# Reciprocal deviations of three branch inputs computed on ScalarE instead of GpSimd, with new step orders on every engine

### What is the reference?

```python
x = x + _layernorm(_L0_attn_ref(_layernorm(x), ...))  # "l0": state-space scan with cumprod and cumsum, D=256, N=64
x = x + _layernorm(_L0_ffn_ref(_layernorm(x), ...))   # "f0": x W^T + b and a correction of rank 32
x = x + _layernorm(_L1_attn_ref(_layernorm(x), ...))  # "a": attention over 1024 rows, softmax, output projection
x = x + _layernorm(_L1_ffn_ref(_layernorm(x), ...))   # "f1": ternary 256->1024, relu squared, ternary 1024->256
# _layernorm(x) = (x - mean(x)) / sqrt(var(x) + 1e-5)
```

### Which lines change?

The deviation of the inputs of f0, a and f1 is computed on ScalarE, in new steps `f0_xrs`, `a_xrs` and `f1_xrs`, each an ln and an exp over a pair of tiles. GpSimd keeps the deviations that go with a mean (the input of l0, the output of f1). The orders of all engines' lists are new. In the diff below the lists of TensorE, and those of STEPS and LAST of VectorE and SyncE, are left out; they shift steps by a few places. On VectorE in STEPS, for instance, `l0_stat.0` now comes after `scores.0`, and `a_lo.0` and `f1_lo.0` come earlier.

```diff
 ACT_FIRST = steps("""
-    l0_hi.0 l0_hi.1 ssm_T.0 pr_sums.0 w_hi.0 l0_hi.2 l0_hi.3 fc_sums.0 l0_proj.0 lin.0 l0_proj.1 abs.0
-    softplus_A.0 exp.0 ln.0 qk.0 ct.0 wo_scale.0 dA.0 u_T.0 v_T.0 l0_out.0 l0_yrs.0 l0_out.1 w_hi.1 l0_out.2
-    l0_yrs.1 l0_yrs.2 f0_hi.0 u_fast.0 l0_out.3 l0_yrs.3 fc_T.0 w_hi.2 f0_hi.1 fc_T.1 f0_hi.2 pr_T.0 w_hi.3
-    f0_hi.3 pr_T.1 f0_out.0 pr_scales.0 f0_yrs.0 f0_out.1 f0_yrs.1 f0_out.2 f0_yrs.2 a_hi.0 f0_out.3 u_sum.0
-    a_hi.1 w_hi.4 f0_yrs.3 a_hi.2 a_hi.3 G.0 G.1 V.0 V.1
+    l0_hi.0 softplus_A.0 l0_hi.1 l0_hi.2 pr_sums.0 ssm_T.0 l0_hi.3 w_hi.0 fc_sums.0 l0_proj.0 l0_proj.1
+    wo_scale.0 abs.0 exp.0 ln.0 lin.0 qk.0 u_T.0 ct.0 dA.0 l0_out.0 v_T.0 w_hi.1 l0_yrs.0 u_fast.0 l0_out.1
+    w_hi.2 l0_yrs.1 fc_T.0 l0_out.2 f0_xrs.0 f0_hi.0 l0_yrs.2 f0_xrs.1 l0_out.3 w_hi.3 l0_yrs.3 f0_hi.1 fc_T.1
+    f0_xrs.2 f0_hi.2 f0_xrs.3 w_hi.4 pr_T.0 f0_out.0 f0_hi.3 f0_yrs.0 f0_out.1 pr_T.1 a_xrs.0 f0_yrs.1 f0_out.2
+    a_hi.0 f0_yrs.2 pr_scales.0 f0_out.3 a_xrs.1 f0_yrs.3 a_hi.1 a_xrs.2 a_hi.2 u_sum.0 a_xrs.3 a_hi.3 G.0 G.1
+    V.0 V.1
 """)
 ACT_STEPS = steps("""
-    scores.0 p_hi.0 scores.1 l0_hi.0 l0_hi.1 p_hi.1 l0_hi.2 scores.2 p_hi.2 pv.0 l0_hi.3 scores.3 pv.1 p_hi.3
-    l0_proj.0 scores.4 p_hi.4 l0_proj.1 abs.0 exp.0 ln.0 wo.0 a_yrs.0 dA.0 pv.2 ct.0 scores.5 p_hi.5 scores.6
-    pv.3 p_hi.6 pv.4 f1_hi.0 wo.1 a_yrs.1 scores.7 p_hi.7 pv.5 l0_out.0 l0_yrs.0 l0_out.1 l0_yrs.1 f1_hi.1 wo.2
-    f0_hi.0 a_yrs.2 l0_out.2 l0_yrs.2 l0_out.3 f0_hi.1 l0_yrs.3 pv.6 pv.7 f0_hi.2 low.0 f1_hi.2 wo.3 f0_out.0
-    a_yrs.3 f0_out.1 f0_yrs.0 f0_hi.3 fc.0 f1_hi.3 sq.0 f0_yrs.1 sq_hi.0 fc.1 f0_out.2 fc.2 f0_yrs.2 low.1 sq.2
-    f0_out.3 sq_hi.1 f0_yrs.3 fc.3 sq_hi.2 fc.4 a_hi.0 sq_hi.3 fc.5 sq.4 sq_hi.4 fc.6 sq_hi.5 fc.7 sq.6 sq_hi.6
-    sq_hi.7 a_hi.1 a_hi.2 a_hi.3 f1_norm_y.0 G.0 f1_norm_y.1 G.1 V.0 f1_norm_y.2 V.1 f1_norm_y.3
+    scores.0 p_hi.0 l0_hi.0 scores.1 l0_hi.1 p_hi.1 scores.2 p_hi.2 l0_hi.2 l0_hi.3 scores.3 pv.0 pv.1 p_hi.3
+    l0_proj.0 scores.4 p_hi.4 l0_proj.1 abs.0 exp.0 ln.0 wo.0 a_yrs.0 dA.0 ct.0 pv.2 f1_xrs.0 scores.5 f1_hi.0
+    pv.3 scores.6 p_hi.5 pv.4 wo.1 p_hi.6 scores.7 a_yrs.1 p_hi.7 pv.5 l0_out.0 l0_yrs.0 l0_out.1 f1_xrs.1
+    l0_yrs.1 wo.2 f0_xrs.0 f0_hi.0 f1_hi.1 a_yrs.2 f0_xrs.1 l0_out.2 pv.6 l0_yrs.2 f0_hi.1 l0_out.3 f1_xrs.2
+    l0_yrs.3 f1_hi.2 pv.7 f0_out.0 f0_xrs.2 f0_yrs.0 low.0 f0_hi.2 wo.3 f0_xrs.3 a_yrs.3 f0_out.1 f0_hi.3
+    f0_yrs.1 f1_xrs.3 fc.0 f1_hi.3 sq.0 fc.1 sq_hi.0 a_xrs.0 f0_out.2 sq_hi.1 a_hi.0 low.1 fc.2 f0_yrs.2 sq.2
+    f0_out.3 fc.3 sq_hi.2 fc.4 sq_hi.3 fc.5 sq.4 f0_yrs.3 sq_hi.4 fc.6 sq_hi.5 fc.7 sq.6 sq_hi.6 sq_hi.7 a_xrs.1
+    a_hi.1 a_xrs.2 a_hi.2 a_xrs.3 a_hi.3 f1_norm_y.0 G.0 G.1 f1_norm_y.1 V.0 V.1 f1_norm_y.2 f1_norm_y.3
 """)
 ACT_LAST = steps("""
-    scores.0 p_hi.0 scores.1 p_hi.1 scores.2 p_hi.2 scores.3 pv.0 scores.4 pv.1 p_hi.3 p_hi.4 wo.0 scores.5
-    a_yrs.0 pv.2 p_hi.5 f1_hi.0 scores.6 p_hi.6 pv.3 scores.7 pv.4 wo.1 a_yrs.1 pv.5 p_hi.7 f1_hi.1 wo.2 a_yrs.2
-    pv.6 f1_hi.2 pv.7 low.0 wo.3 a_yrs.3 f1_hi.3 fc.0 fc.1 sq.0 sq_hi.0 fc.2 low.1 sq_hi.1 sq.2 fc.3 sq_hi.2
-    fc.4 sq_hi.3 fc.5 sq.4 sq_hi.4 fc.6 sq_hi.5 fc.7 sq.6 sq_hi.6 sq_hi.7 f1_norm_y.0 f1_norm_y.1 f1_norm_y.2
-    f1_norm_y.3
+    scores.0 p_hi.0 scores.1 p_hi.1 scores.2 pv.0 p_hi.2 scores.3 p_hi.3 scores.4 pv.1 wo.0 a_yrs.0 p_hi.4
+    scores.5 f1_xrs.0 p_hi.5 f1_hi.0 pv.2 scores.6 p_hi.6 pv.3 wo.1 pv.4 a_yrs.1 scores.7 pv.5 f1_xrs.1 p_hi.7
+    f1_hi.1 wo.2 a_yrs.2 pv.6 pv.7 f1_xrs.2 low.0 f1_hi.2 wo.3 a_yrs.3 f1_xrs.3 f1_hi.3 fc.0 fc.1 sq.0 sq_hi.0
+    sq_hi.1 low.1 fc.2 sq.2 fc.3 sq_hi.2 fc.4 sq_hi.3 fc.5 sq.4 sq_hi.4 fc.6 sq_hi.5 fc.7 sq.6 sq_hi.6 sq_hi.7
+    f1_norm_y.0 f1_norm_y.1 f1_norm_y.2 f1_norm_y.3
 """)
 DVE_FIRST = steps("""
-    l0_stat.0 l0_stat.1 ssm_norm.0 l0_stat.2 take.0 l0_lo.0 l0_lo.1 l0_stat.3 v_norm.0 l0_lo.2 w_lo.0 l0_lo.3
-    b_center.0 pr_scale.0 o_center.0 lin_center.0 A_coef.0 delta.0 cum.0 biggest.0 fc_scale.0 num.0 rden.0
-    u_gate.0 z.0 wo_center.0 s.0 w.0 big_diag.0 xs.0 fc_sign.0 l0_res.0 f0_stat.0 scales.0 l0_res.1 f0_lo.0
-    pr_sign.0 f0_stat.1 l0_res.2 f0_stat.2 w_lo.1 l0_res.3 f0_lo.1 f0_stat.3 f0_lo.2 u_parts.0 f0_lo.3 f0_res.0
-    a_stat.0 w_lo.2 f0_res.1 w_lo.3 a_stat.1 f0_res.2 a_lo.0 v_parts.0 a_stat.2 f0_res.3 h_bound.0 a_stat.3
-    h_one.0 a_lo.1 a_lo.2 a_lo.3 w_lo.4 h_scale.0 G.0 G.1 V.0 V.1
+    l0_stat.0 l0_stat.1 l0_stat.2 l0_stat.3 ssm_norm.0 take.0 l0_lo.0 l0_lo.1 l0_lo.2 l0_lo.3 o_center.0 w_lo.0
+    A_coef.0 v_norm.0 fc_scale.0 pr_scale.0 u_gate.0 b_center.0 delta.0 cum.0 lin_center.0 wo_center.0 rden.0
+    num.0 biggest.0 z.0 big_diag.0 s.0 w.0 xs.0 scales.0 fc_sign.0 l0_res.0 pr_sign.0 f0_stat.0 l0_res.1
+    f0_stat.1 f0_lo.0 l0_res.2 v_parts.0 w_lo.1 f0_stat.2 f0_lo.1 l0_res.3 f0_stat.3 f0_lo.2 u_parts.0 f0_lo.3
+    f0_res.0 a_stat.0 w_lo.2 f0_res.1 a_stat.1 f0_res.2 a_stat.2 a_lo.0 f0_res.3 a_lo.1 a_stat.3 a_lo.2 a_lo.3
+    h_bound.0 w_lo.3 h_one.0 w_lo.4 h_scale.0 G.0 G.1 V.0 V.1
...
 POOL_FIRST = steps("""
-    l0_stat.0 l0_stat.1 l0_stat.2 l0_stat.3 pr_below.0 den.0 fc_below.0 f0_stat.0 f0_stat.1 f0_stat.2 f0_stat.3
-    a_stat.0 a_stat.1 a_stat.2 a_stat.3
+    l0_stat.0 l0_stat.1 l0_stat.2 l0_stat.3 pr_below.0 den.0 fc_below.0
 """)
 POOL_STEPS = steps("""
-    keep.0 l0_stat.0 l0_stat.1 l0_stat.2 l0_stat.3 den.0 f1_stat.0 f1_stat.1 f0_stat.0 f0_stat.1 f0_stat.2
-    f1_stat.2 f0_stat.3 f1_stat.3 sq.1 a_stat.0 a_stat.1 sq.3 sq.5 a_stat.2 sq.7 a_stat.3 f1_ystat.0 f1_add.0
-    f1_ystat.1 f1_ystat.2 f1_add.1 f1_add.2 f1_ystat.3 f1_add.3
+    keep.0 l0_stat.0 l0_stat.1 l0_stat.2 l0_stat.3 den.0 sq.1 sq.3 sq.5 sq.7 f1_ystat.0 f1_add.0 f1_ystat.1
+    f1_add.1 f1_ystat.2 f1_ystat.3 f1_add.2 f1_add.3
 """)
 POOL_LAST = steps("""
-    f1_stat.0 f1_stat.1 f1_stat.2 f1_stat.3 sq.1 sq.3 keep.0 sq.5 sq.7 f1_ystat.0 f1_ystat.1 f1_add.0 f1_ystat.2
-    f1_add.1 f1_ystat.3 f1_add.2 f1_add.3
+    sq.1 keep.0 sq.3 sq.5 sq.7 f1_ystat.0 f1_ystat.1 f1_add.0 f1_ystat.2 f1_add.1 f1_ystat.3 f1_add.2 f1_add.3
 """)
 SP_FIRST = steps("""
-    w_ssm.0 w_pr.0 w_small.0 w_fc.0 l0_tr.0 l0_tr.1 l0_tr.2 w_wo.0 l0_tr.3 w_lin.0 w_vo.0 w_qk.0 f0_tr.0 f0_tr.1
+    w_vo.0 w_ssm.0 w_pr.0 w_fc.0 w_small.0 l0_tr.0 l0_tr.1 l0_tr.2 l0_tr.3 w_qk.0 w_wo.0 w_lin.0 f0_tr.0 f0_tr.1
     f0_tr.2 f0_tr.3 a_tr.0 a_tr.1 a_tr.2 a_tr.3 load.0
 """)
...
 FRONT_ONLY = ("load", "w_ssm", "w_wo", "w_small", "w_lin", "w_qk", "w_vo", "w_fc", "w_pr", "abs", "exp", "ln", "delta", "cum", "dA", "ct", "num", "den", "rden", "z", "s", "w", "xs",
-              "a_stat", "a_norm", "a_xT", "a_hi", "a_lo", "a_tr", "G", "V")
+              "a_stat", "a_norm", "a_xT", "a_hi", "a_lo", "a_tr", "a_xrs", "G", "V")
 
 
 def in_front(s):
@@ -956,6 +955,8 @@
                     powers(step[:2] + "y", F_bank(s), xn_f, j)
                 if step in ("l0_yrs", "f0_yrs", "a_yrs"):
                     rstd(b, step[:-4] + "y", j)
+                if step in ("f0_xrs", "a_xrs", "f1_xrs"):
+                    rstd(b, step[:-4], j)
                 if step == "f1_xT":
                     act.wait_ge(T_full, b * NT + T_USE[s] + 1)
                     act.activation(xT_b[:, j, HI], kd(T_bank(s)), ACT.Copy) \
@@ -1539,8 +1540,8 @@
 
             def run(b, s):
                 step, j = s
-                if step in ("l0_stat", "f0_stat", "a_stat"):
-                    rstd(b, step[:-5], j)
+                if step == "l0_stat":
+                    rstd(b, "l0", j)
                 if step == "den":
                     pool.wait_ge(ct_ready, b + 1)
                     pool.tensor_tensor(den[:, :], ct[:, :], ssm_eps[:, 0:1].broadcast_to([P, H]), ALU.add) \
@@ -1549,8 +1550,6 @@
 
                     pool.wait_ge(rstd_ready["l0"], b * 4 + 4)
                     pool.tensor_tensor(m_keep[:, :], nm["l0"][:, :], neg_one[:, :], ALU.mult).then_inc(mean_kept, 1)
-                if step == "f1_stat":
-                    rstd(b, "f1", j)
                 if step == "f1_ystat":
                     rstd(b, step[:-6] + "y", j)
                 if step == "sq":
```

More of the change, by code:

```diff
@@ L36 @@
 PE_FIRST = steps("""
-    ssm_T.0 lin.0 l0_proj.0 l0_proj.1 qk.0 u_T.0 v_T.0 big_T.0 u_fast.0 l0_out.0 l0_out.1 big_B.0 l0_out.2
-    fc_T.0 l0_out.3 fc_T.1 pr_T.0 f0_out.0 pr_T.1 pr_scales.0 f0_out.1 u_sum.0 f0_out.2 f0_out.3 h_T.0 h_B.0 G.0
-    G.1 V.0 V.1
+    ssm_T.0 lin.0 l0_proj.0 l0_proj.1 qk.0 u_T.0 v_T.0 big_T.0 u_fast.0 big_B.0 l0_out.0 l0_out.1 fc_T.0
+    l0_out.2 fc_T.1 l0_out.3 pr_T.0 f0_out.0 pr_T.1 f0_out.1 pr_scales.0 f0_out.2 u_sum.0 f0_out.3 h_T.0 h_B.0
+    G.0 G.1 V.0 V.1
 """)
 PE_STEPS = steps("""
-    scores.0 scores.1 scores.2 scores.3 pv.0 scores.4 pv.1 l0_proj.0 scores.5 l0_proj.1 wo.0 pv.2 scores.6 pv.3
+    scores.0 scores.1 scores.2 pv.0 scores.3 scores.4 pv.1 l0_proj.0 scores.5 l0_proj.1 scores.6 wo.0 pv.2 pv.3
     scores.7 pv.4 wo.1 pv.5 l0_out.0 l0_out.1 wo.2 l0_out.2 pv.6 l0_out.3 pv.7 f0_out.0 low.0 wo.3 f0_out.1 fc.0
```

(25 more changed lines are left out.)

### What does the profiler show before the change?

How to read it: one execution, slowest core, us unless ns; L and a number is a source line. 1 busy time by engine, 2 the same in 40 slices (tenths; PEclk the granted TensorE clock), 3 DMA queues, 4 the chain that set the end, 5 groups by cost and what they waited for, 6 DMA issues and landing times.

```text
span 534.9 us, 9080 instructions
## 1 busy us (share of the span) xinstructions
PE 458.3 (86%) x2940; PEld 302.5 (57%) x2940; DVE 430.6 (81%) x1014; ACT 369.3 (69%) x805; POOL 177.4 (33%) x284
## 2 busy tenths in 40 slices
PE   2429846899899999899899998998999999988892
PEld 1115632556675586466775674666855865675372
DVE  7698982797998976989999967989999767666562
ACT  5634952479679955877789935896799556664962
POOL 3562240110043646301335644110435450001346
PEclk9965686999989999999899999999999999999998
DMA  7600425096374042484442152853740416474102
GB/s 266 176 1 0 61 45 133 0 153 126 59 138 80 1 93 106 111 164 82 94 83 55 20 137 78 161 113 59 137 78 0 78 39 138 79 122 77 20 1 78
DMA packets 139637, 46.05 MB, mean 86 GB/s; under 512 B 135677, under 2 KB 135870, under 8 KB 139358
## 3 DMA queue, kind: packets, MB, share of 16 engines
q1 hardware_dynamic: 139614, 45.77, 40.7%
HBM read 8.00 MB, written 4.19 MB: 23 GB/s over the span
## 4 chain that ended last, share of the span: by engine, by line
PE 42%; DVE 27%; ACT 11%; issue 8%; DMA 8%; POOL 2%; SPq 0%; POOLq 0%; DVEq 0%; ACTq 0%
PE ps_S L636 18%; PE ps_T L636 11%; PE ps_T L757 4%; DVE nmax L1442 4%; PE ps_F L636 4%; DMA xT_f<-xn_f 3%; DVE xn_f L1311 3%; DVE pre L1372 2%; DMA xT_b<-xn_b 2%; PE ps_T L761 2%; PE ps_F L698 2%; DVE st_l L1282 2%; ACT pr L1019 2%; ACT r L1029 2%; DVE xn_b L1319 1%
## 5 line engine op out<-in xcount | busy, mean ns | idle before, releaser
L636 PE MATMUL ps_S<-xT_a,gT 128*128 128x512 f16 x384 | 86.9, 379 | 5.9 <-ACT pr L979 5.9
L636 PE MATMUL ps_S<-xT_b,t_fc 128*128 128x512 f16 x256 | 65.8, 378 | 2.5 <-DVE tT L1438 2.1
L636 PEld LDWEIGHTS ps_S<-xT_a,gT 128*128 128x128 f16 x384 | 36.8, 98 | 49.1 <-ACT pr L979 8.2
L757 PE MATMUL ps_T<-vv,pT 128*128 128x256 f16 x512 | 61.2, 273 | 2.0 <-DVE on L1453 1.0
L636 PE MATMUL ps_T<-t_pr,r 128*128 128x256 f16 x512 | 57.1, 273 | 2.1 <-DVE r L1469 2.1
L757 PEld LDWEIGHTS ps_T<-vv,pT 128*128 128x128 f16 x512 | 49.5, 98 | 13.5 <-DVE on L1453 1.9
L636 PEld LDWEIGHTS ps_T<-t_pr,r 128*128 128x128 f16 x512 | 49.8, 98 | 9.6 <-DVE r L1469 2.9
L1526 POOL TENSOR_TENSOR ve_f<-power_f,ln_eps 128x2 f32<-128x2 f32 x32 | 9.2, 287 | 134.8 <-DVE xn_b L1319 89.6
L979 ACT ACTIVATE pr<-ps_S,nmax,c_qk 128x1024 f32<-128x1024 f32 x32 | 38.4, 1199 | 17.4 <-DVE nmax L1445 16.8
L1427 DVE TENSOR_TENSOR p_part<-pr,p_part 128x1024 f16<-128x1024 f32 x32 | 38.8, 1212 | 5.6 <-ACT p_part L986 5.6
L636 PEld LDWEIGHTS ps_S<-xT_b,t_fc 128*128 128x128 f16 x256 | 24.2, 97 | 32.6 <-issue 2.8
(11 more groups left out here) (253 smaller groups left out, 1041.8 us busy)
## 6 DMA issues: line engine op xcount, KB each, us to landing
xin<-in_x SPq DMA_DIRECT2D x8, 512.0 KB, 4.1
out<-xb SPq DMA_DIRECT2D x16, 256.0 KB, 2.2
r<-in_pr_w SPq DMA_DIRECT2D x1, 1024.0 KB, 7.9
r<-in_fc SPq DMA_DIRECT2D x1, 1024.0 KB, 9.9
pT<-p_part SPq DMA_TRANSPOSE x64, 3.2
xT_f<-xn_f SPq DMA_TRANSPOSE x32, 3.3
xb<-in_vo SPq DMA_DIRECT2D x1, 512.0 KB, 3.8
xb<-in_qk SPq DMA_DIRECT2D x1, 512.0 KB, 5.1
```

Of the source, the lines that this page charges most:

```text
L636: last = pe.matmul(dst, lhsT, rhs, start=(n == 0), stop=(n == len(terms) - 1))
L757: pe.matmul(out, pT[:, j % 2, HI, q, :], vv[:, r, q, :], start=(q == 0 and r == HI), stop=False)
```

### How fast was the old version?

| | before |
|---|---|
| median of 3 runs | 536.98 us (535.37 to 538.64) |
| profiled execution, its own time | 536.78 us |
| span of the profile | 534.9 us |
| TensorE (PE) busy | 458.3 us, 86% |
| VectorE (DVE) busy | 430.6 us, 81% |
| ScalarE (ACT) busy | 369.3 us, 69% |
| GpSimd (POOL) busy | 177.4 us, 33% |

### What was predicted before the run?

The prediction took TensorE to bound the middle and chains of small steps the setup; gains in setup, middle batches and last batch, less 1.4 us for ScalarE's added work, summed to about -2.5 us, giving 534.5 us (529.0 to 541.0).

### What happened to the run time?

Change in run time: -1.1%.

| | before | after |
|---|---|---|
| median of 13 runs each | 538.64 us (535.27 to 541.68) | 532.31 us (531.14 to 533.59) |
| ratio, 95% interval | | 0.9886 (0.9856 to 0.9916) |
| profiled execution, its own time | 536.78 us | 533.59 us |
| span of the profile | 534.9 us | 531.7 us |

The kernel became 1.1% faster, and its runs lie closer together: 2.5 us from the lowest to the highest, where the kernel before has 6.4 us. The two traces differ by 3.2 us only: the one is of a run in the lower half of those of before, the other of the longest run of after. The runs of before fall into two groups: six of 535.3 to 537.0 us (median 535.8), one of 538.6, and six of 540.1 to 541.7 us (median 541.1).

The account below looks back on a forecast made before the run.

Parts of the forecast that it names:

- the three rounds were to gain 0.9 us: The three middle batches, where the only gap is about 6 us each: -0.3 us each.
- the cost of 1.4 us on ScalarE: Over four batches, ScalarE's added 6.4 us a batch delays evictions and exponentials that TensorE waits for: +1.4 us.
- TensorE bounds the middle rounds, and the setup is a chain of small steps: Middle stretches: TensorE busy about 107.5 of 114 us; 85 us setup: TensorE busy half, small-step chains set its length.
- The setup gains 1.7 us by cheaper deviations and 0.5 by its orders: Setup: one a and one f0 deviation on the chain, -1.7 us; new order of loads and steps, -0.5 us.
- The waits of about 9 us: Setup: TensorE's two waits of about 9 us, which the new order could partly take away or lengthen; put at -0.5 us.
- The last batch gains 0.8 us: Last batch: f1's deviation stands alone before its transpose, so its cheaper form gives -0.8 us.
- A deviation ahead of an exponential or an eviction stalls everything behind it, some 541 us: In-order ScalarE waits for VectorE's squares: 1.5 us a batch more, setup 1 us longer; slower by over 0.5%: chance 0.28.

### Why was the prediction right on the direction and low on the size?

The prediction gave 534.5 us (529.0 to 541.0) from 536.98, as a sum of -2.5 us. Measured were 532.31 us, against 538.64 us for the kernel before in as many runs, a change of -6.3 us. About half of it, 3.2 us, is the difference of the two traces; the rest is that six of the 13 runs of before took 540.1 to 541.7 us and no run of after is long in this way (the six shortest of before have a median of 535.8 us, 3.5 above after). The sum had no term for this second half. That it came near the first half, -2.5 against -3.2, is in part luck: the three rounds were to gain 0.9 us and lost 1.1, and the cost of 1.4 us on ScalarE was not seen.

**The main cause is the new setup, the stretch before the loop.** With the new setup and the old loop the kernel took 533.6 us, ratio 0.988 to the kernel before, the same as the full change; with the new loop and the old setup it took 537.8 us, ratio 0.997. Adding the new loop to the new setup brought nothing in the traces (spans of 531.7 and 531.5 us). The setup gained in two ways.

The first way is its end. From the last product of the branch f0, which ends at 72.3 us before and 72.7 after, to the attention's first product it took 13.1 us before and 9.9 after. The input of a goes there through a chain of small steps. In the chain that ended last of the kernel before:

```profile
72.16 0.80 ACT xn_f L923 x2
...
73.75 0.79 ACT xn_f L923 x2
74.54 0.61 ACT w_o L873
...
75.37 0.21 ACT rs_f0y L900
...
75.61 0.88 DVE xf L1328 x2
...
77.72 1.75 POOL ve_a L1526
...
79.55 0.70 POOL rs_a L1528
...
85.33 4.69 PE ps_S L636 x12
```

ScalarE wrote two upper parts (L923) and cast a weight (`w_o`) before it finished f0's last deviation at 75.6 us, and GpSimd then needed 2.5 us for the last deviation of a, from 77.72 to 80.25. In the kernel after f0's last deviation comes right behind its squares, but for one other deviation, and is done 1.7 us behind f0's last product instead of 3.3; a's last takes 0.54 us:

```profile
72.69 0.84 ACT xn_f L889 x4
...
74.17 0.21 ACT rs_f0y L899
...
74.41 0.88 DVE xf L1329 x2
...
76.81 0.30 ACT ve_a L896
...
77.14 0.21 ACT rs_a L899
...
82.53 7.55 PE ps_S L635 x21
```

With the new orders and GpSimd's deviations the last one of a took 1.26 us:

```profile
76.67 0.37 POOL ve_a L1526
...
77.12 0.82 POOL rs_a L1528
```

There the attention's first product started at 83.04 us, 10.3 us after the last f0 product. So of the 3.2 us by which this stretch became shorter, some 2.8 came with the orders and 0.4 with the move on top of them. ScalarE's part of these orders alone, with a's deviations on ScalarE and the other engines' lists as before, gained nothing (538.4 us beside 538.2): VectorE's list then waited instead, though the one trace of it is of a run with a low clock as well.

The second way is TensorE's clock, and the two traces of before and after don't show it, as both are of runs without the fall. In the trace of a run of 541.7 us, with the old setup changed on ScalarE at its end only, the granted clock fell from 1.00 to 0.50 (2.4 to 1.2 GHz) shortly after 66 us, behind an idle stretch of 1.9 us, and f0's last four groups of six products took 1.46 to 1.49 us each instead of 0.82. This cost 4.9 us from f0's third group of products to its last, as much as the run is longer than that of the trace of before (541.7 and 536.8 us); from the attention's first product on the two take the same time (449.0 and 449.6 us). With that stretch filled by eight useless products, and nothing else changed, the kernel took 0.37% less than before (interval 0.12 to 0.63%), and none of 12 runs went above 540 us where 7 of 23 runs of before did. With three more idle stretches filled it took 0.45% less (0.19 to 0.71%), again with no run above 540 us in 12. In the kernel after TensorE works through this part, from 59 to 73 us, with waits of 1.2 us at most; the clock rises to 1.00 at about 64 us there and stays to 74 us, and none of 13 runs is more than 1.3 us above the median. That the clock links the filled stretch to the missing long runs is argued, not shown: it fits the traces, but there is no trace of the unchanged old kernel in a run above 540 us, and what makes the clock fall in one run and not in another stays open.

Point by point:

- *TensorE bounds the middle rounds, and the setup is a chain of small steps.* This held. Rounds 2 and 3 became 0.2 and 0.6 us shorter, near the 0.3 each of the sum; round 1 became 1.9 us longer (below).
- *The setup gains 1.7 us by cheaper deviations and 0.5 by its orders.* Of the terms for the traces this one was a little small (2.8 us measured), and had its two parts the wrong way round. In the traces the orders alone took 2.3 us off the setup (85.3 to 83.0) and the move another 0.5 (to 82.5). The waits of about 9 us on which the 0.5 was set were not where it came from: TensorE still waits 11.8 and 9.5 us early in the setup. The place was the last 13 us, where TensorE's idle time shrank from 12.1 to 8.9 us.
- *The spread of the kernel before.* This is the term that was missing. The prediction took the median of three runs, 536.98 us, where thirteen gave 538.64, and put nothing for it. The longer runs are a cost of the old setup. With the stretch filled the time fell by 2.0 us (0.37%), of which about 1.2 us is the absence of the runs above 540 us (the 23 runs of before in that series have a mean of 540.2 us, the 16 below 540 one of 539.1).
- *The last batch gains 0.8 us.* It gained 1.5: 84.1 to 82.9 us up to the output product, and 23.5 to 23.2 behind it.
- *ScalarE's added work costs 1.4 us over four batches.* The added steps measured 23.8 us against the 25 expected, but under the new orders no cost of them is left in the balance. With these orders, and the deviations back on GpSimd, every stage was longer, and the kernel took 536.6 us instead of 532.3.
- *A deviation ahead of an exponential or an eviction stalls everything behind it, some 541 us.* The loss is real and larger than priced, but the stall was not where it was put. With the move alone, each deviation directly ahead of its use in the old lists, the kernel took 546.8 us, the rounds 1.8, 2.4 and 3.1 us longer, yet ScalarE waited only 2.5 us in the whole trace for squares ahead of these deviations. What grew were TensorE's waits, for f1's transposes from 2.8 to 6.9 us and for exponentials from 5.9 to 7.0. How ScalarE's added steps lead to them was not followed further. With the new orders this loss does not appear.

Round 1 went the other way: 117.6 us after, 115.7 before. It is long where the new setup meets the new loop (118.2 with the orders alone), not with either by itself (115.7 and 115.7); with the move alone it is long too (117.5). Of it 0.9 us lies between the first attention product and the first scores (12.4 against 13.3 us), where the granted clock is still low after the wait: over the first 6 us it was 0.52 after and 0.67 before. The rest is not explained.

VectorE's 9 us of saved busy time are not what made the kernel faster. Ten microseconds of it are the squares for a's deviation. In the kernel before one of them, in VectorE's timeline (start, duration), took 2.11 us instead of 0.41:

```profile
295.30 0.41 DVE L1319 SCALAR_TENSOR_TENSOR xn_f<-xf 128x256 f32<-128x256 f32 x1
...
297.13 2.11 DVE L1319 SCALAR_TENSOR_TENSOR xn_f<-xf 128x256 f32<-128x256 f32 x1
```

At the same time GpSimd squared a 1024-wide tile:

```profile
296.82 2.14 POOL L1559 TENSOR_TENSOR rl_more<-rl_more 128x1024 f32<-128x1024 f32 x1 [2.52 <-ACT rl_more L1019]
```

The new loop orders keep the two apart (22.3 us for these squares before, 12.2 after, and 12.2 with the orders alone too), but the old loop with the new setup still has them at 22.3 us, with VectorE busy for 431.3 us, and is as fast as the full change. The Trainium skill, page "SBUF — State Buffer", section "SBUF: two separate sides", says that VectorE, in an instruction with two SBUF inputs, and a GpSimd instruction that reads SBUF take a common port pair exclusively for the whole instruction, and that the other blocks. The squares have two SBUF inputs (`xf` twice). The trace agrees: the squares, which start 0.3 us after GpSimd's product, end 0.3 us after it, at 299.2 us.

### What carries over to other kernels?

Cheaper steps and the order of steps are one change: the same move cost 8 us in the old lists and gained about 4 us in new ones, and a better order on one engine alone (ScalarE's, at the end of the setup) gained nothing, because VectorE's list waited in its place. Look at the one-off setup as hard as at the loop: here 85 us of 535 held nearly the whole gain. When a kernel's runs spread by more than its rival's, three runs are too few to forecast from: ask what its longest runs pay for, take a trace of one, and look at the granted clock behind short idle stretches of TensorE.

### What did the runs show of the hardware that was not expected?

- Useless products made the kernel faster: eight more 128x256 fp16 products in an idle stretch of the setup took 1.04 us and cut the kernel's time by 0.37%.
- The granted clock fell from 1.00 to 0.50 in the middle of work, about 1 us behind the end of an idle stretch of 1.9 us, and that in only two of the five traces whose setup has the old orders and no added products. In another trace, with products added, it stayed at 1.00 through an idle stretch of 1.6 us in the same place. Over 63 runs of the kernel before, the 24 with a mean granted clock of 0.942 or less have a median of 540.85 us and the 39 with a higher one 538.69 us; the mean alone does not tell a run with the fall, as the kernel with one stretch filled shows 0.942 in a trace without it.
- The same add of GpSimd on 128x2 took 0.20 us at 70.99 and 75.35 us, where VectorE was idle, and 0.64 us at 68.10 and 1.75 us at 77.72, where VectorE was writing a part of a weight and lower parts.
